# Bounding the decay of a recurrent mixer on ScalarE (relu, then subtract) in place of VectorE's clip

### What is the reference?

```
x_conv = silu(conv(x_proj) + conv_b)
dt     = softplus(dt_in @ W_dt + b_dt)
alpha  = sigmoid(dt * 0.1)
gated  = (1 - alpha) * sigmoid(mean(Bm)) * x_conv
alpha_c = clip(alpha, 0.01, 0.99)
h[t]   = alpha_c[t] * h[t-1] + gated[t]          # along the sequence
y      = (h * sigmoid(mean(Cm)) + D * x_conv) * silu(z)
out    = y @ W_out
```

### What does the change do?

VectorE's `tensor_scalar` on `al` (max with 0.01, min with 0.99) goes. ScalarE, which wrote al = 0.5 + 0.5 th in one activation, now writes relu(0.49 - 0.5 th) into `al` and then 0.99 minus it in place: two activations of the same 128 x 1024 size with a semaphore between them. That is min(0.5 + 0.5 th, 0.99); the lower bound is left out. The memset of the sequence starts, in `chain` part 1, now waits for `al` itself. `chain` counts 6 steps in place of 7, and the waits on its counts are renumbered.

```diff
-CHAIN = 7
-B_USED, C_USED = 4, 6
+CHAIN = 6
+B_USED, C_USED = 3, 5
+SCANNED = 4
...
+        room = sb("room", [P, 1])
...
+            gp.memset(room[:, :], 0.99 - 0.5).then_inc(s_cst, 1)
...
                     if not (static and g < 2):
-                        act.wait_ge(s_ch, g * CHAIN - 2 * CHAIN + 5)
-                    act.activation(al[:, :, :], th[:, :, :], ACT.Copy, bias=0.5, scale=0.5).then_inc(s_al, 1)
+                        act.wait_ge(s_ch, g * CHAIN - 2 * CHAIN + SCANNED)
+                    act.activation(al[:, :, :], th[:, :, :], ACT.Relu, bias=room[:, :], scale=-0.5).then_inc(s_room, 1)
+                    act.wait_ge(s_room, g)
+                    act.activation(al[:, :, :], al[:, :, :], ACT.Copy, bias=0.99, scale=-1.0).then_inc(s_al, 1)
...
                     step(ve.scalar_tensor_tensor(gbuf[:, :, :], th[:, :, :], -1.0, xc[:, prv], ALU.add, ALU.mult))
+                elif part == 1:
+                    after(1)
                     ve.wait_ge(s_al, g)
-
-                    step(ve.tensor_scalar(al[:, :, :], al[:, :, :], 0.01, 0.99, ALU.max, ALU.min))
-                elif part == 1:
-                    after(2)
                     step(ve.memset(al[:, :, :].rearrange("p a (s l) -> p a s l", s=SPG)[:, :, :, 0], 0.0))
```

More of the change, by code:

```diff
@@ L258, in block_kernel @@
         s_al = sem("s_al")
+        s_room = sem("s_room")
         s_lt = sem("s_lt")
@@ L508, in _ @@
             gp.iota(iot[:, 200:201], [[0, 1]], base=PAIRS, channel_multiplier=1).then_inc(s_cst, 1)
-            gp.wait_ge(s_cst, 14)
+            gp.wait_ge(s_cst, 15)
             gp.affine_select(out=ident[:, :], in_=ident[:, :], compare_op=ALU.not_equal, fill=1.0,
@@ L633, in setup @@
                 last.then_inc(s_wtp, 1)
-            pe.wait_ge(s_cst, 16)
+            pe.wait_ge(s_cst, 17)
             pe.wait_ge(s_wg, 16)
@@ L1295, in chain @@
                 elif part == 2:
-                    after(4)
+                    after(3)
                     for c_ in range(HALVES):
@@ L1301, in chain @@
                 elif part == 3:
-                    after(5)
+                    after(4)
                     step(ve.scalar_tensor_tensor(hbuf[:, :, :], gates[:, 1:2, :].broadcast_to([P, HALVES, GROUP]), 1.0,
@@ L1306, in chain @@
                 else:
-                    after(6)
+                    after(5)
                     for c_ in range(HALVES):
@@ L1312, in chain @@
                     step(last)
-                    after(7)
+                    after(6)
                     ve.wait_ge(s_out, g)
```

### Where does the old version spend its time?

The page is one execution under the profiler, slowest core; times in us unless marked ns, Lnnn a source line. Parts: engine busy times, 40 slices in busy tenths (PEclk is TensorE's granted clock), DMA queues, the critical chain, the costliest instruction groups (busy, mean ns, idle before and its releaser), DMA issues. The chain is left out here.

```text
span 483.1 us, 8729 instructions
## 1 busy us (share of the span) xinstructions
PE 430.5 (89%) x2412; PEld 309.0 (64%) x2412; DVE 394.7 (82%) x836; ACT 291.0 (60%) x406; POOL 311.7 (65%) x346
## 2 busy tenths in 40 slices
PE   0889969999999999995999999999999999996653
PEld 0777424555555455544889898888988998553442
DVE  5999985999999999984987677676777775987975
ACT  2783567788888988886444443444444454688440
POOL 3657777777777775740277777777777777745210
PEclk9999979999999999997999999999999999999677
DMA  8701149121121312152578776666666651049996
GB/s 243 185 2 47 51 110 171 59 92 49 56 93 47 95 45 83 46 148 68 157 199 228 233 201 181 186 186 177 179 182 166 181 153 62 8 65 187 201 211 163
DMA packets 70940, 62.77 MB, mean 130 GB/s; under 512 B 9034, under 2 KB 63214, under 8 KB 70912
## 3 DMA queue, kind: packets, MB, share of 16 engines
q1 hardware_dynamic: 57728, 35.37, 28.7%
q0 software_dynamic: 10944, 25.52, 20.1%
q10 hardware_dynamic: 2240, 1.57, 1.1%
HBM read 38.94 MB, written 29.64 MB: 142 GB/s over the span
## 5 line engine op out<-in xcount | busy, mean ns | idle before, releaser
L582 POOL DMA_INDIRECT moe_out<-xnT,dst_u x142 | 146.5, 1032 | 67.4 <-issue 31.7
L568 POOL DMA_INDIRECT moe_in<-xn,slot_u x128 | 132.8, 1038 | 46.2 <-issue 35.0
L1122 ACT ACTIVATE xn<-PA 128x1024 f32<-128x1024 f32 (+1 forms) x36 | 36.5, 1015 | 60.2 <-PE PA L830 53.1
L1482 DVE TENSOR_TENSOR xn<-xn,PB 128x1024 f32<-128x1024 f32 (+1 forms) x36 | 43.4, 1206 | 33.8 <-PE PB L830 30.2
L864 PE MATMUL PD<-xnT,xn 128*128 128x128 f32 x536 | 65.7, 275 | 0.0
L864 PEld LDWEIGHTS PD<-xnT,xn 128*128 128x128 f32 x536 | 62.8, 192 | 0.5 <-issue 0.5
L708 PE MATMUL PC<-xc,Wc 128*128 128x512 f32 x128 | 59.5, 609 | 0.0
L721 PE MATMUL PA<-xnT,Wtap 128*128 (+4 forms) x128 | 58.8, 603 | 0.0
L721 PEld LDWEIGHTS PA<-xnT,Wtap 128*128 128x128 f32 x128 | 25.0, 196 | 32.0 <-issue 32.0
L708 PEld LDWEIGHTS PC<-xc,Wc 128*128 128x128 f32 x128 | 24.0, 197 | 24.6 <-issue 24.6
L1345 DVE SCALAR_TENSOR_TENSOR acc<-PA,cw,acc 128x510 f32<-128x510 f32 (+2 forms) x48 | 35.5, 739 | 2.5 <-ACT acc L1023 2.3
(11 more groups left out here) (214 smaller groups left out, 911.6 us busy)
## 6 DMA issues: line engine op xcount, KB each, us to landing
xnT<-in_L_ffn_w_dram SPq DMA_DIRECT2D x108, 128.0 KB, 2.2
xn<-moe_in SPq DMA_DIRECT2D x31, 266.0 KB
out_dram<-moe_out POOLq DMA_DIRECT2D x10, 512.0 KB, 15.0
out_dram<-xacc SPq DMA_DIRECT2D x7, 512.0 KB, 3.5
xacc<-moe_out POOLq DMA_DIRECT2D x6, 512.0 KB, 6.8
moe_out<-xnT,dst_u POOLq DMA_INDIRECT x142
moe_in<-zrow SPq DMA_DIRECT2D x8, 266.0 KB, 6.7
moe_in<-xn,slot_u POOLq DMA_INDIRECT x128
```

The lines of the kernel that those rows point to most:

```text
L568: gp.indirect_dma_start(xs_dram, bass.IndirectOffsetOnAxis(ap=slot_u[:, k, j:j + 1], axis=0), xn_row[:, j, :], None).then_inc(s_scat, 16)
L582: gp.indirect_dma_start(yt_dram, bass.IndirectOffsetOnAxis(ap=dst_u[:, t, j:j + 1], axis=0), yo[t % OUTS][:, j, :], None, bounds_check=PAI ...
L1122: act.activation(halves(sil, t), halves(PA[:, :], t), ACT.Silu).then_inc(s_sil, 1)
L1482: ve.tensor_tensor(halves(hid[b], t), halves(sil, t), halves(PB[:, :], t), ALU.mult).then_inc(s_hid, 1)
```

### How long did it take before?

| | before |
|---|---|
| median of 3 runs | 484.81 us |
| profiled execution, its time / its span | 485.24 / 483.1 us |
| granted TensorE clock, mean | 0.961 |
| PE busy, whole span | 430.5 us (89%) |
| DVE busy, whole span | 394.7 us (82%) |
| ACT busy, whole span | 291.0 us (60%) |
| mixer, 140 to 180 us: PE / DVE / ACT busy of 40 us | 39.13 / 38.88 / 33.65 us |
| experts, 300 to 360 us: PE / DVE / ACT busy of 60 us | 60.00 / 43.49 / 25.89 us |
| two successive `th` (L1035) on ACT start at | 183.94 and 197.39 us: a step of 13.45 us |
| last scatter to the experts starts (POOL L568) | 211.8 us |
| first expert matmul group on PE (L807) starts | 222.33 us |

### What happened to the run time?

Run time stayed within half a per cent, up by 0.36%.

The change took 486.19 us (median of 42 executions, 484.14 to 488.74) against 484.76 us for the kernel before, measured beside it: ratio 1.0036, 95% interval 1.0027 to 1.0046. It is slower, by 1.4 us between the medians and 1.8 us by the ratio; I had forecast 2.2 us faster.

What follows compares the result with a forecast made beforehand. A loop closing after two steps (26.6 us, 13.3 a step) was taken to bound the mixer; 1 to 3 us gained before the experts, less 0.5, plus 1.2 in the tail, about 2.2 in all: 482.6 us, range 480.6 to 484.9.

Steps and rivals of the forecast that it cites:

- the loop that was added up: Mixer steps: a loop over ScalarE, TensorE and VectorE closing after two steps, 26.6 us, or 13.3 a step.
- 1 to 3 us before the experts: Ten mixer steps before the experts: 0.1 to 0.3 us kept a step, a gain of 1 to 3 us.
- 0.5 predicted: Held last mixer step before the experts: 0.5 us lost, since its abs also moves behind the table load.
- a mere shift: Start of the experts: they only start earlier, by 1 us or so.
- untouched: Expert tiles: TensorE's own work, busy 60.00 of 60 us, so the experts only start earlier.
- The tail's gain of 1.2 us: Last steps: the clip leaves the chain that ended last, 0.60 us twice, with ScalarE's second activation ready in time: 1.2 us.
- The slower way that I named: `tg` and later projection lengthen the ScalarE and TensorE loop 0.2 us past the old step: about 486 us; over 0.5% slower, 0.10.

### Why was the prediction wrong?

The main cause: the time taken from VectorE was put back, on ScalarE, into a loop that closes every step, so that the mixer steps stayed as long as before (13.45 us a step, 13.44 before). The loop runs from the end of the softplus through the tanh, the two activations of the decay, the recurrence and the next softplus. With the second activation (1.06 us, and 0.09 more for the relu's bias from a tile) it takes 13.43 us, and VectorE, which did not wait for the decay in these steps before, waits 0.19 to 0.29 us for it in each step. The number that shows what the second activation costs is the kernel with the clip taken out and nothing put in its place: its step is 12.92 us, 0.5 shorter. So the gain before the experts was gone, and 1.4 us of loss came on top. The loss does not come from the last steps: with the change made only before the experts the kernel took 486.52 us against 484.48, the whole loss, and with the change made only in the last steps 485.17, a ratio whose interval (0.9996 to 1.0043) holds no change. Its parts, as far as the profiled pair shows them, are 1.0 us before the experts, 1.0 us at the lower clock and 0.6 us in the expert tiles.

Point by point:

- **The step that failed first: the loop that was added up is not the one that closes.** I predicted that a loop over two steps (softplus, tanh, decay, table load, abs, exp, ln, `tg` on ScalarE; spread and `out` on TensorE; the add and the recurrence on VectorE) would close at 26.6 us, 13.3 a step. That sum was right: without VectorE's wait for the decay the loop is 11.51 + 3.18 + 11.90 = 26.59 us by estimate. It holds three small errors that cancel: ScalarE's leg became 11.51 us and not 11.4, the clip was worth 0.60 us and not 0.69, since instructions overlap by 0.1, and TensorE's leg was 3.18 and not 3.45 us. What I left out is the shorter loop through the decay itself. Its parts in the trace before were 2.62 us from the softplus to the decay, 1.06 for one more activation and 9.47 from the product with the gate to the next softplus, 13.15 in all; the relu's bias and the two hand-overs between instructions, 0.26 us, bring it over the 13.3 of the other. With VectorE's last convolution tap moved ahead of its wait for the decay, and so out of the short loop, the steps alternated between 13.16 and 13.66 us, 26.82 for two, so that the two-step loop then held them.
- **"1 to 3 us before the experts" failed.** From the first tanh to the first expert tile it took 146.87 us and 145.86 before. Of the 1.0 us lost, 0.7 lie in the last step before the experts (12.27 against 11.58 us from the last tanh to the experts, 0.5 predicted), the rest in the early steps: one from 89.13 to 102.91 us took 13.78. With the old decay put back in that last step alone it took 11.77 us, 0.5 less.
- **The start of the experts was taken as a mere shift, and was not.** In the trace of the change the first two expert tiles took 11.40 us in place of 10.40: the lower clock lasted 10.24 us in place of 6.83. I did not foresee it. Four traces have 10.24 us, all with the change before the experts and the last tap behind the wait for the decay, and there the two tiles took 11.36 to 11.58 us; four have 6.83 us, with tiles of 10.27 to 10.70. The length of the idle stretch ahead does not decide it: with the old decay in the last step TensorE idled 4.15 us as before, and the tiles still took 11.54 us, and with the last tap moved ahead of that wait it idled 4.84 us and they took 10.44. What differs is when in the idle stretch the clock fell: 1.0 to 1.5 us before TensorE went on in the four slow ones, and at most 0.4 us before it in the others. What sets this moment stays open. The granted clock averaged over the whole of the timed executions was 0.9597 for the change and 0.9623 before. The three other kernels with the long stretch have 0.960 to 0.962 and the three other ones with the short stretch 0.962 to 0.963. The 3.41 us more at half the clock would make 0.0035 by estimate, so the long stretch may well be common with the change, but these means do not say where the clock was low.
- **The expert tiles were taken as untouched, and were not.** They became 0.02 us longer each, 0.6 us in all. That is not the moved work: the kernel before with only the new 4-byte tile added in the same place shows it too (165.78 us from the third to the last tile, 165.17 without), and the change with this tile allocated last does not (165.16). On the whole kernel's time the effect is below what these runs resolve.
- **The tail's gain of 1.2 us was partly there, and worth nothing.** After the last transfers of the experts VectorE got from the first product of the recurrence to the one with the gate in 1.80 us in place of 2.40, and in the last step in 1.67 in place of 1.87; there it waited 0.45 us for the decay, which I had said would be ready. But the end hung as much on the transfers that add the experts' rows. They started 1.97 us later because the experts ended later, the stores behind them started 1.46 us later, and the span grew by 1.5 us. The chain of the kernel before ended in VectorE and did not show how close the other path was: the first store that needs VectorE's last adds waited only 1.0 us for them (478.20 to 479.17 us).
- **The slower way that I named** (a longer loop of ScalarE and TensorE, about 486 us) hit the time by luck: the steady step grew by 0.01 us and not by 0.2.

In the profiled pair the sum is: 1.0 us before the experts, 1.0 at the lower clock and 0.6 in the tiles, together the 2.6 us by which the last expert tile came later after the first tanh; less 0.67 us by which the first tanh came earlier, and 0.4 regained behind the experts: 1.5 us of span. These are parts of one pair of traces; only the 0.5 us of the last step and the 0.6 us of the tiles were also found by taking their cause away, in one trace each time.

And had the steps become shorter, little might have come of it. Without the clip the last tanh before the experts stood 6.1 us earlier, and the experts started 1.07 us earlier: GpSimd's scatters, one every 1.3 us, ended at 216 us, and TensorE waited for the rows loaded behind them. That kernel took 483.60 us against 484.48, ratio 0.9999 (0.9974 to 1.0025).

### What carries over to other kernels?

Moving work from a busy engine to one with room on average helps only if the new place is outside the loop that sets the step and outside those only a little shorter: add up every loop that holds the moved instruction, the shortest one too, with the hand-overs in it, before counting the saving. A wait inside a loop belongs to the other loop that it waits for. Then follow the saving to the next stage and ask what else that stage waits for; here scatters on a third engine, and at the end transfers that ran beside the chain that was printed. When a change adds a tile, allocate it last, or run the kernel before with the tile alone.

### What did the runs show of the hardware?

- A tile of 4 bytes a partition, allocated ahead of the big ones, made the expert tiles on TensorE 0.5% longer (5.00 against 4.97 us); allocated behind them it did not (six traces with it in front, one with it behind). Which operand it is was not tried.
- A relu with its bias in a tile took 1150 ns for 128 x 1024, a copy with a constant 1057.
- With the same 4.15 us of idle time ahead, the lower clock lasted 6.83 us in one kernel and 10.24 in another, and the first two tiles took 10.40 and 11.54 us. In the short case the clock fell 0.2 us before TensorE went on, in the long one 1.1 us before.
- With VectorE's steps shorter, GpSimd's scatters became slower: 1124 ns each from 85 to 205 us without the clip, 1050 ns before (one trace each). The cause was not tried.
